# Two layers of ternary attention and a gated feed-forward: in the first block the gate and up matrices are rounded ahead of the down and output matrices

## The chip, the cores and the metric

The kernel runs on one core of a Trainium2 chip. The metric is device time in microseconds (us). The engines are called PE (TensorE, matmuls), PEld (its weight loads), DVE (VectorE), ACT (ScalarE), POOL (GpSimd) and SP (SyncE, which here issues all DMAs).

## The reference

The input x has 4 x 1024 rows of 256 channels. Each of two layers computes `xn = layernorm(x)`, `s = attention(xn)`, `g = silu(ffn(xn))` and `x = x + s * g`. What matters here is layer 0, whose matrices are ternary:

```
attention: gamma = max(mean(|w|), 1e-5);  w_eff = clip(round(w / gamma), -1, 1);  y = (x @ w_eff.T) * gamma   # wq, wk, wv, wo
ffn:       q(w) = clip(round(w / (mean(|w|) + 1e-8)), -1, 1)
           hidden = sigmoid(x @ q(w1).T) * (x @ q(w2).T);  out = hidden @ q(w3).T      # w1, w2: 704 x 256; w3: 256 x 704
```

w1 is called the gate matrix below, w2 the up matrix, w3 the down matrix and wo the output matrix. Layer 1 has full-precision matrices and a sparsified hidden layer; the change does not touch it.

## The kernel before, in words

**Stages.** Each layer is a `gate_pass` (layer norm, feed-forward, and the projections to q, k and v) followed by an `attention_pass`. The gate pass walks over 8 blocks of 512 rows. Within a block of layer 0 the chunks stand in the order `("h",0,0), ("qk",0), ("h",0,1), ("h",0,2), ("h",1,0), ("qk",1), ("h",1,1), ("v",), ("h",1,2)`. Below, h(k, half, m) is a hidden chunk of block k: 8 matmuls of PE (L807), four for gate and four for up, each with 512 columns; ACT's sigmoid (L533); DVE's product, called `hidden` (L656). qk(k, c) is 8 matmuls (L818), ACT's rounding to bfloat16 (L559) and DVE's remainders, `rest_qk` (L669, L672). v is 16 matmuls (L829). The products with the down matrix (`down(k, half)`, L844, 24 matmuls) run a block later, behind h(k+1, 0, 1) and h(k+1, 1, 1). `turn` (L776) transposes the normalised rows of the next block behind h(k, 1, 1).

**Who waits for whom.** Every engine runs a fixed list in order; semaphores tie them. PE has two pairs of PSUM banks for chunks, so a chunk's gate part waits for `gate_taken` of the chunk two before it, and its up part for `hid_done` of that chunk (for a qk chunk, `rest_done`). DVE does in each block also the layer norm of the next one: two halves of statistics (L210, L214, L216) ahead of h(k,0,0) and h(k,0,1), POOL's reciprocal deviation `rstd` (L468), and two pairs of `xn` (L222), one ahead of h(k,0,2), one behind it. POOL computes the low parts of the hidden values (`low_part`, L477) and of q and k (`low_qk`, L483), which read and write the same memory as DVE.

**Rounding the weights.** `TernaryWeights` does it for a list of matrices. ACT takes the sum of magnitudes of each (L158), one matmul with ones adds the partitions (L167; it waits until all matrices of the list are summed), DVE works out the thresholds (`vector_begin`, L173 to L177), and then rounds each matrix in two instructions: `tensor_scalar` (L192) and `scalar_tensor_tensor` (L195). Gate, up and down are 128 x 1536 each and are one list, `f0w`; q, k, v and the output matrix are 128 x 512 each and the other, `a0w`. `TernaryBegin` says where in the order of each engine the steps stand:

- DVE: thresholds of `f0w`; the first block's `low_xT` (L637); then gate, up, thresholds of `a0w`, q, k; behind h(0,0,0) v; behind h(0,0,1) down and output.
- PE: the sums of `f0w` (L167), `turn`, the sums of `a0w`, then a wait until gate and up are rounded, then block 0; ahead of qk(0,0) a wait for q and k, ahead of v one for v and ahead of down(0,0), in block 1, one for down.
- ACT: three magnitudes of `f0w`, the two halves of `take_xT` (L518), four of `a0w`, then block 0, whose first sigmoid loads a table.
- SP: x of block 0, gate, up, down, q, k, v, output, then x of block 1.

Of the kernel before, what the change touches and what calls it, by code (L numbers as in the profile page):

```python
# [29 lines left out]
P = 128  # L30
# [28 lines left out]
STACK = HG * T * 2  # L59
GATE_0 = {"x_in": 65536, "xn": 69632, "xT_0_0": 73728, "xT_1_0": 77824, "xT_0_1": 81920, "xT_1_1": 86016, "w": 90112,  # L60
          "up": 96256, "act_gate": 108544, "hid": 112640, "hT0": 124928, "hT1": 137216, "sig": 149504, "down": 153600,
          "rest": 159744, "parts": 163840, "v_out": 176128, "g_out": 184832, "up_raw": 0, "heads_raw": 37440}
# [62 lines left out]
class TernaryWeights:  # L125


    def __init__(self, nc, name, matrices, floor, eps, count, gammas, g0, scaled=False):
        starts = [sum(w for _, w, _ in matrices[:n]) for n in range(len(matrices))]
        self.nc, self.gammas, self.g0, self.n, self.scaled = nc, gammas, g0, len(matrices), scaled  # L130
        self.floor, self.eps, self.count = floor, eps, count
        self.pieces = [(dram, out, at, w) for at, (dram, w, out) in zip(starts, matrices)]
        self.width = sum(w for _, w, _ in matrices)
        self.columns = 2 * self.width + P + 3 * self.n
        self.loaded = [nc.alloc_semaphore(f"{name}_loaded{i}") for i in range(self.n)]
        self.summed = nc.alloc_semaphore(f"{name}_summed")
        self.totalled = nc.alloc_semaphore(f"{name}_totalled")
        self.gamma_step = nc.alloc_semaphore(f"{name}_gamma_step")
        self.below_done = nc.alloc_semaphore(f"{name}_below_done")
        self.parts_done = nc.alloc_semaphore(f"{name}_parts_done")  # L140

    def areas(self):
        w, n = self.width, self.n
# [20 lines left out]
    def tensor(self, pe):  # L164
        _, _, ones, sums, _, _ = self.areas()
        pe.wait_ge(self.summed, self.n + 1)
        self.nc.tensor.matmul(self.total[:, 0:self.n], ones, sums, start=True, stop=True).then_inc(self.totalled, 1)  # L167

    def vector_begin(self, dve):
        _, _, _, _, above, below = self.areas()  # L170
        gamma = self.gammas[:, self.g0:self.g0 + self.n]
        dve.wait_ge(self.totalled, 1)
# [55 lines left out]
class TernaryBegin:  # L228


    def __init__(self, up, heads):
        self.up, self.heads = up, heads

    def load(self, sp):
        self.up.load(sp)
        self.heads.load(sp)

    def scalar(self, act, stage):
        if stage == 0:
            self.up.scalar(act)  # L240
        else:
            self.heads.scalar(act)
            self.heads.scale_ready(act)

    def vector(self, dve, stage):
        if stage == 0:
            self.up.ones(dve)
            self.heads.ones(dve)
        elif stage == 1:
            self.up.vector_begin(dve)  # L250
        elif stage == 2:
            self.up.vector(dve, 0)
            self.up.vector(dve, 1)
            self.heads.vector_begin(dve)
            self.heads.vector(dve, 0)
            self.heads.vector(dve, 1)
        elif stage == 3:
            self.heads.vector(dve, 2)
        else:
            self.up.vector(dve, 2)  # L260
            self.heads.vector(dve, 3)

    def tensor(self, pe, stage):
        if stage == 0:
            self.up.tensor(pe)
        elif stage == 1:
            self.heads.tensor(pe)
            self.up.ready(pe, 2)
        elif stage == 2:
            self.heads.ready(pe, 2)  # L270
        elif stage == 3:
            self.heads.ready(pe, 3)
        else:
            self.up.ready(pe, 3)


def group_end(b, g):
# [59 lines left out]
def gate_pass(nc, place, layer, x_dram, g_dram, stack_dram, v_dram, begin, w_up_parts, w_down_parts, w_qkv_parts, kept,  # L337
# [311 lines left out]
    def vector(dve, late, beside):  # L649
# [75 lines left out]
        for k in range(BLOCKS):  # L725
            for n, chunk in enumerate(SEQ):
# [5 lines left out]
                else:  # L732
# [51 lines left out]
    def tensor(pe, heads_before, late, beside):  # L784
# [800 lines left out]
def build(nc, x, consts_dram, small_dram, ones_dram, a0_w, a0_wo, f0_up, f0_down, a1_w, a1_wo, f1_up, f1_down, out):  # L1585
# [20 lines left out]
    with ExitStack() as ctx:  # L1606
# [15 lines left out]
        flat_up = up[:].rearrange("p w k c m -> p w (k c m)")  # L1622
        flat_w = w[:].rearrange("p w k m -> p w (k m)")
        f0w = TernaryWeights(nc, "f0w", [(f0_up[:, 0:half], half, flat_up[:, 0]),
                                         (f0_up[:, half:2 * half], half, flat_up[:, 1]),
                                         (f0_down, 6 * D, down[:].rearrange("p c d -> p (c d)"))],
                             0.0, 1e-8, HID[0] * D, gammas, 6)
        a0w = TernaryWeights(nc, "a0w", [(a0_w[:, i * wide:(i + 1) * wide], wide, flat_w[:, i]) for i in range(3)]
                             + [(a0_wo, wide, wo0[:].rearrange("p c d -> p (c d)"))],
                             1e-5, 0.0, D * D, gammas, 0, scaled=True)  # L1630
        f0w.raw, a0w.raw = place("up_raw", [P, f0w.columns], F32)[:], place("heads_raw", [P, a0w.columns], F32)[:]
        f0w.total, a0w.total = kept.ps[:, 6], kept.ps[:, 7]
        gate_0 = gate_pass(nc, place, 0, x, g_dram[0], stack_dram[0], v_dram[0], TernaryBegin(f0w, a0w), [up], [down], [w],
                           kept, gammas[:, 4:5])
        heads_0 = attention_pass(nc, placed("a0", HEADS_0), 0, x, gate_0, g_dram[0], x1_dram, stack_dram[0], v_dram[0],
                                 ones_rows, [wo0], kept)
# [152 lines left out]
```

## Time and profile before

| | |
|---|---|
| median of three runs | 1622.4 us (1620.88 to 1622.73) |
| the profiled execution, its own time | 1614.49 us |
| its span, from first to last instruction | 1612.7 us |
| PE busy | 1491.4 us, 92% of the span |
| DVE, ACT, POOL busy | 78%, 58%, 30% |

The profiled execution is one run and some 8 us shorter than the median; durations come from it. Where an engine's row shows "[idle before <-releaser]", the idle time stood ahead of the row's first instruction and was ended by the one named. A row that ends in x8 merges eight instructions: the start of the first and the time that they took together.

### The profile page before, as it was taken

To read this page: it belongs to the slowest core of one execution; us is meant where nothing else is said; L and a number is where in the kernel's file an instruction comes from. 1 tells how busy PE (TensorE), PEld (TensorE's weight loads), DVE (VectorE), ACT (ScalarE), POOL (GpSimd) and SP (SyncE) were. 2 spreads that over 40 slices of the span, in tenths; PEclk is the share of its full clock that TensorE was granted. 3 is DMA by queue.
4 is the path that set the end of the run, shared out by engine and by line. 5 is a ranking of instruction groups with operands and counts; after the bars stand their busy time and mean duration, and the time that the engine had idled before them with its cause. 6 is when DMAs were issued, how large, how long until landed. Compare 5 with 4: busy or idle time off the path is not lost.

```text
span 1612.7 us, 52082 instructions
## 1 busy us (share of the span) xinstructions
PE 1491.4 (92%) x22426; PEld 966.3 (60%) x22426; DVE 1257.1 (78%) x1923; ACT 940.6 (58%) x1354; POOL 482.4 (30%) x647
## 2 busy tenths in 40 slices
PE   3999998999999999887999999985899999999996
PEld 3877775555555555446888888874455555555543
DVE  6665646898988988827888888886699898898861
ACT  4654453776776766673444444430477677676674
POOL 2454541235334344341000000000133433433434
PEclk9999998999999999999999999997799999999999
DMA  3468712433514425013122112235542451442401
GB/s 114 128 166 185 191 67 68 109 72 103 127 48 130 102 64 173 3 56 123 34 80 79 61 66 80 76 72 106 82 124 58 105 127 44 127 105 60 105 4 53
DMA packets 119973, 148.21 MB, mean 92 GB/s; under 512 B 10720, under 2 KB 92768, under 8 KB 119392
## 3 DMA queue, kind: packets, MB, share of 16 engines
q1 hardware_dynamic: 119744, 144.88, 34.6%
q8 instruction: 177, 2.90, 0.8%
q14 instruction: 52, 0.43, 0.1%
HBM read 93.19 MB, written 50.86 MB: 89 GB/s over the span
## 4 chain that ended last, share of the span: by engine, by line
PE 79%; DVE 12%; issue 3%; DMA 2%; ACT 2%; POOL 1%; SPq 0%; POOLq 0%; DVEq 0%; ACTq 0%
PE ps L1486 15%; PE ps L1528 14%; PE ps L1550 14%; PE ps L807 13%; PE ps L844 10%; DVE max_in L1378 5%; PE ps L818 4%; PE ps L1490 3%; PE ps L1464 3%; PE ps L829 2%; ACT a_probs L1350 1%; PE ps L1454 1%; PE ps L776 1%; DVE f_hT L477 1%; DVE f_beats L692 1%
## 5 line engine op out<-in xcount | busy, mean ns | idle before, releaser
L1378 DVE TENSOR_REDUCE max_in<-ps 128x2 f32<-128x1024 f32 (+3 forms) x768 | 702.6, 948 | 136.7 <-PE ps L1486 81.8
L1350 ACT ACTIVATE a_probs<-ps 128x1024 f32<-128x1024 f32 (+3 forms) x768 | 599.9, 809 | 268.7 <-PE ps L1528 265.8
L1486 PE MATMUL ps<-a_stack 96*32 96x512 bf16 (+5 forms) x5736 | 423.5, 331 | 30.4 <-DVE max_in L1378 18.8
L1528 PE MATMUL ps<-a_stack 99*32 99x512 bf16 (+3 forms) x6144 | 389.1, 330 | 10.0 <-DMA a_stack<-maxT 3.8
L1550 PE MATMUL ps<-a_probs,a_v 128*17 128x512 f32 (+3 forms) x3072 | 321.9, 492 | 2.7 <-ACT a_probs L1350 0.9
L1486 PEld LDWEIGHTS ps<-a_stack 96*32 96x32 bf16 (+1 forms) x5736 | 162.3, 97 | 236.7 <-issue 94.8
L807 PE MATMUL ps<-f_xT,f_up 128*128 128x512 f32 (+1 forms) x1152 | 289.8, 403 | 12.2 <-DVE f_xT L637 4.4
L1283 POOL TENSOR_SCALAR_AFFINE_SELECT a_probs<-a_probs 128x512 f32<-128x512 f32 x256 | 166.4, 650 | 379.1 <-ACT a_probs L1350 379.1
L807 PEld LDWEIGHTS ps<-f_xT,f_up 128*128 128x128 f32 (+1 forms) x1152 | 213.9, 189 | 67.6 <-DVE f_hid L656 6.7
L1490 PE MATMUL ps<-causal,ident_b 128*32 128x128 bf16 (+1 forms) x3820 | 216.0, 221 | 0.0
L1528 PEld LDWEIGHTS ps<-a_stack 99*32 99x32 bf16 x6144 | 134.6, 97 | 121.5 <-DVE max_in L1378 33.9
L844 PE MATMUL ps<-f_down,f_hT 128*128 128x256 f32 (+1 forms) x1152 | 159.5, 294 | 24.3 <-DVE f_hT L477 20.2
L844 PEld LDWEIGHTS ps<-f_down,f_hT 128*128 128x128 f32 (+1 forms) x1152 | 148.3, 195 | 36.8 <-DVE f_hT L477 23.0
L1490 PEld LDWEIGHTS ps<-causal,ident_b 128*32 128x32 bf16 (+1 forms) x3820 | 113.0, 98 | 49.0 <-issue 32.0
L533 ACT ACTIVATE f_act_gate<-ps 128x512 f32<-128x512 f32 x112 | 66.5, 594 | 93.8 <-PE ps L807 93.7
L656 DVE TENSOR_TENSOR f_hid<-ps,f_act_gate 128x512 f32<-128x512 f32 x112 | 76.7, 685 | 54.7 <-ACT f_act_gate L533 38.9
L1550 PEld LDWEIGHTS ps<-a_probs,a_v 128*17 128x17 f32 x3072 | 79.9, 97 | 60.0 <-issue 9.9
L468 POOL TENSOR_TENSOR rstd<-var_eps,minus_half 128x4 f32<-128x4 f32 x16 | 18.9, 1180 | 313.4 <-DVE var_eps L216 313.2
L539 ACT ACTIVATE f_mag<-f_hid 128x512 f32<-128x512 f32 x64 | 40.4, 631 | 108.7 <-DVE f_hid L656 97.6
L477 POOL TENSOR_TENSOR f_hT<-f_hid,f_hT 128x512 fp32r<-128x512 f32 (+1 forms) x48 | 62.0, 1294 | 81.3 <-ACT f_hT L546 81.1
L818 PE MATMUL ps<-f_xT,f_w 128*128 128x512 f32 x320 | 81.6, 401 | 4.7 <-DVE f_hid L656 4.7
L1251 POOL CAST max_parts<-max_tmp 128x32 bf16<-128x32 f32 x32 | 10.7, 334 | 215.4 <-DVE max_tmp L1389 215.4
(99 smaller groups left out, 1315.3 us busy)
## 6 DMA issues: line engine op xcount, KB each, us to landing
a_stack<-qk_parts SPq DMA_DIRECT2D x384, 128.0 KB
qk_parts<-f_parts SPq DMA_DIRECT2D x32, 768.0 KB, 5.9
values<-f_v_out SPq DMA_DIRECT2D x16, 544.0 KB, 4.3
a_v<-values SPq DMA_DIRECT2D x64, 136.0 KB, 2.8
gate<-f_g_out SPq DMA_DIRECT2D x16, 512.0 KB, 3.0
a_g_in<-gate SPq DMA_DIRECT2D x32, 256.0 KB, 3.8
f_x_in<-in_x SPq DMA_DIRECT2D x8, 512.0 KB, 4.9
a_x_old<-in_x SPq DMA_DIRECT2D x16, 256.0 KB, 2.9
```

The costliest lines, as they stand in the source:

```text
L477: ops.tensor_tensor(hT[1][0:w, half, m], hid[0:w, half, m], hT[0][0:w, half, m].bitcast(F32), ALU.subtract).then_inc(low_done, 1)
L656: nc.vector.tensor_tensor(hid[0:w, half, m], banks(k, ("h", half, m))[0:w, 1], act_gate[0:w, n % 2], ALU.mult).then_inc(hid_done, 1)
L807: ins = nc.tensor.matmul(out, w_up_parts[wp][:, which, ki, half * NCH + m, 0:w], xT[xp][k % 2][:, ki], start=(ki == 0 and c == 0), stop=(k ...
L818: ins = nc.tensor.matmul(out, w_qkv_parts[wp][:, w, ki, c * P:(c + 1) * P], xT[xp][k % 2][:, ki], start=(ki == 0 and n == 0), stop=(ki == ...
L844: ins = nc.tensor.matmul(ps_down[:, i // 2, (i % 2) * D:(i % 2 + 1) * D], hT[hp][0:w, half, m, i * P:(i + 1) * P], w_down_parts[wp][0:w, h ...
L1283: nc.gpsimd.affine_select(block_, block_, [[0, HG], [1, P]], ALU.is_ge, zero, base=0, channel_multiplier=-1).then_inc(masked, 1)
L1350: nc.scalar.activation(probs[:, at:at + 2, 0:w], pair_at(("E", no), w), ACT.Exp).then_inc(exp_done, 1)
L1378: nc.vector.tensor_reduce(max_in[:, gn % 2, piece, 2 * p:2 * p + 2, i], pair_at(("M", no), w), AX.X, ALU.max).then_inc(max_taken, 1)
L1486: ins = nc.tensor.matmul(out[c:c + strip], q_stack[g][0:PRODUCTS, head, i * P + c:i * P + c + strip], k_stack[g][0:PRODUCTS, head, piece * ...
L1490: ins = nc.tensor.matmul(out[c:c + strip, w - P:w], ident_b[:, c:c + strip], causal[:], start=False, stop=True, skip_group_check=True)
L1528: ins = nc.tensor.matmul(out[c:c + VW], k_stack[g][0:PRODUCTS + MAXROWS, head, j * P + c:j * P + c + VW], q_stack[g][0:PRODUCTS + MAXROWS, ...
L1550: ins = nc.tensor.matmul(ps_pv[h * VW:h * VW + VC, q0 - t * BANK:q0 - t * BANK + w], v[b % 2][:, j, g * HG + h], probs[:, (s * HG + h) % R ...
```

## The change

The list `f0w` keeps gate and up; down becomes a list of its own, `f0d`, with its own sums, ones matmul and thresholds. The order of the steps becomes:

- DVE: thresholds of `f0w`, gate; `low_xT`; up, thresholds of `a0w`, q, k; behind h(0,0,0) v; behind h(0,1,2), the last hidden chunk of block 0, thresholds of `f0d` and down; behind h(1,0,0) output.
- PE: the sums of `f0w`, `turn`, a wait until gate is rounded; the gate half of h(0,0,0); the sums of `a0w` and a wait for up; its up half. Ahead of v the sums of `f0d`.
- ACT: two magnitudes, `take_xT`, four of `a0w`, the one of `f0d`, then as before.
- SP: down is loaded behind the output matrix instead of ahead of q.

The two semaphores that counted the rounding's steps become one, as do two of the sums; DVE clears one more 128 x 128 area to ones at the start.

```
-        self.totalled = nc.alloc_semaphore(f"{name}_totalled")
-        self.below_done = nc.alloc_semaphore(f"{name}_below_done")
-        self.parts_done = nc.alloc_semaphore(f"{name}_parts_done")
+        self.rounded = nc.alloc_semaphore(f"{name}_rounded")
...
 class TernaryBegin:
+    DOWN_AT, OUT_AT = (0, 1, 2), (1, 0, 0)
...
     def load(self, sp):
         self.up.load(sp)
         self.heads.load(sp)
+        self.down.load(sp)
...
     def scalar(self, act, stage):
...
             self.heads.scalar(act)
+            self.down.scalar(act)
             self.heads.scale_ready(act)
...
         elif stage == 1:
             self.up.vector_begin(dve)
+            self.up.vector(dve, 0)
         elif stage == 2:
-            self.up.vector(dve, 0)
             self.up.vector(dve, 1)
             self.heads.vector_begin(dve)
             self.heads.vector(dve, 0)
             self.heads.vector(dve, 1)
-        elif stage == 3:
-            self.heads.vector(dve, 2)
-        else:
-            self.up.vector(dve, 2)
-            self.heads.vector(dve, 3)
+    def vector_between(self, dve, k, half, m):
+        if (k, half, m) == (0, 0, 0):
+            self.heads.vector(dve, 2)
+        if (k, half, m) == self.DOWN_AT:
+            self.down.vector_begin(dve)
+            self.down.vector(dve, 0)
+        if (k, half, m) == self.OUT_AT:
+            self.heads.vector(dve, 3)
...
         elif stage == 1:
-            self.heads.tensor(pe)
-            self.up.ready(pe, 2)
+            self.up.ready(pe, 1)
...
         elif stage == 3:
+            self.down.tensor(pe)
             self.heads.ready(pe, 3)
         else:
-            self.up.ready(pe, 3)
+            self.down.ready(pe, 1)
+    def tensor_between(self, pe):
+        self.heads.tensor(pe)
+        self.up.ready(pe, 2)
...
-                    if not sparse and k == 0 and half == 0 and m < 2:
-                        begin.vector(dve, 3 + m)
+                    if not sparse:
+                        begin.vector_between(dve, k, half, m)
...
             for which, full in ((0, gate_full), (1, up_full)):
+                if not sparse and (k, half, m, which) == (0, 0, 0, 1):
+                    begin.tensor_between(pe)
```

## Rows read from the trace of the kernel before

**Rows 1.** The page: granted clock in 40 slices; the chain's shares by engine.
```profile
PEclk9999998999999999999999999997799999999999
...
PE 79%; DVE 12%; issue 3%; DMA 2%; ACT 2%; POOL 1%; SPq 0%; POOLq 0%; DVEq 0%; ACTq 0%
```

**Rows 2.** The chain that ended last, 0 to 250 us: start, us, what.
```profile
22.80 3.78 PE ps L807 x8
26.58 2.28 PE ps L818 x8
...
45.01 0.87 PE ps L776 x8
...
47.79 3.67 PE ps L807 x16
...
63.43 1.84 PE ps L807 x8
```

**Rows 3.** Instructions of ACT in order of time, magnitudes of the weights.
```profile
9.85 1.48 ACT L158 ACTIVATE f_up_raw<-f_up_raw 128x1536 f32<-128x1536 f32 x1 [0.31 <-DMA f_up_raw<-in_f_up]
...
11.74 1.48 ACT L158 ACTIVATE f_up_raw<-f_up_raw 128x1536 f32<-128x1536 f32 x1 [0.32 <-DMA f_up_raw<-in_f_down]
```

**Rows 4.** Instructions of PE in order of time.
```profile
13.46 0.56 PE L167 MATMUL ps<-f_up_raw 128*128 128x3 f32 x2 [13.46 <-ACT f_up_raw L158]
...
39.91 2.08 PE L818 MATMUL ps<-f_xT,f_w 128*128 128x512 f32 x4 [4.71 <-DVE f_hid L656]
```

**Rows 5.** The rounding's lines on DVE, by form: min/median/max ns.
```profile
L192 DVE TENSOR_SCALAR f_heads_raw<-f_heads_raw x4: 477/486/1371, 23.4 to 35.6; 128x512 f32<-128x512 f32 x4
L192 DVE TENSOR_SCALAR f_up_raw<-f_up_raw x3: 1011/1011/1014, 17.1 to 32.0; 128x1536 f32<-128x1536 f32 x3
...
L195 DVE SCALAR_TENSOR_TENSOR f_w<-f_heads_raw x3: 751/751/754, 23.9 to 28.0; 128x512 fp32r<-128x512 f32 x3
L195 DVE SCALAR_TENSOR_TENSOR f_up<-f_up_raw x2: 1818/1819/1820, 18.1 to 20.9; 128x1536 fp32r<-128x1536 f32 x2
L195 DVE SCALAR_TENSOR_TENSOR f_down<-f_up_raw x1: 2604/2604/2604, 33.0 to 33.0; 128x1536 fp32r<-128x1536 f32 x1
L195 DVE SCALAR_TENSOR_TENSOR a_wo<-f_heads_raw x1: 1631/1631/1631, 37.0 to 37.0; 128x512 fp32r<-128x512 f32 x1
```

**Rows 6.** Instructions of DVE in order of time, 10 to 100 us.
```profile
14.05 0.16 DVE L173 TENSOR_SCALAR gammas<-ps 128x3 f32<-128x3 f32 x1 [3.36 <-PE ps L167]
...
15.71 1.47 DVE L637 TENSOR_TENSOR f_xT<-ps,f_xT 128x512 fp32r<-128x512 f32 x2 [1.23 <-ACT f_xT L518]
...
25.75 0.74 DVE L210 BATCH_NORM_STATS2 bn<-f_x_in 128x6 f32<-128x256 f32 x2
...
31.39 0.69 DVE L656 TENSOR_TENSOR f_hid<-ps,f_act_gate 128x512 f32<-128x512 f32 x1
...
39.18 0.68 DVE L656 TENSOR_TENSOR f_hid<-ps,f_act_gate 128x512 f32<-128x512 f32 x1
...
49.73 0.68 DVE L656 TENSOR_TENSOR f_hid<-ps,f_act_gate 64x512 f32<-64x512 f32 x1 [2.04 <-PE ps L807]
...
55.85 0.69 DVE L656 TENSOR_TENSOR f_hid<-ps,f_act_gate 128x512 f32<-128x512 f32 x1
57.03 2.55 DVE L222 TENSOR_SCALAR f_xn<-f_x_in,mv,rstd 128x256 f32<-128x256 f32 x2 [0.49 <-POOL rstd L468]
...
63.30 0.68 DVE L656 TENSOR_TENSOR f_hid<-ps,f_act_gate 128x512 f32<-128x512 f32 x1
```

**Rows 7.** Instructions of POOL in order of time.
```profile
49.93 1.29 POOL L477 TENSOR_TENSOR f_hT<-f_hid,f_hT 128x512 fp32r<-128x512 f32 x1 [1.47 <-ACT f_hT L546]
51.78 1.28 POOL L477 TENSOR_TENSOR f_hT<-f_hid,f_hT 128x512 fp32r<-128x512 f32 x1 [0.56 <-ACT f_hT L546]
```

**Rows 8.** Busy time in stretches: length, PE, PEld, DVE, ACT, POOL, clock, DMA.
```profile
40.00:44.00 4.00, 4.00 (x10) 3.13 (x11) 2.45 (x5) 0.86 (x2) 0.00 (x0) 0.50 0.47 105
50.42:63.98 13.56, 13.56 (x73) 11.67 (x71) 11.26 (x20) 7.98 (x14) 9.24 (x8) 1.00 0.22 75
```

More of the change, by code:

```diff
@@ L61 @@
           "up": 96256, "act_gate": 108544, "hid": 112640, "hT0": 124928, "hT1": 137216, "sig": 149504, "down": 153600,
-          "rest": 159744, "parts": 163840, "v_out": 176128, "g_out": 184832, "up_raw": 0, "heads_raw": 37440}
+          "rest": 159744, "parts": 163840, "v_out": 176128, "g_out": 184832, "up_raw": 0, "down_raw": 25152, "heads_raw": 38016}
 HEADS_0 = {"stack_0": 0, "stack_1": 16384, "stack_2": 32768, "stack_3": 49152, "probs": 65536, "v_1": 98304, "v_0": 188928,
@@ L166, in tensor @@
         pe.wait_ge(self.summed, self.n + 1)
-        self.nc.tensor.matmul(self.total[:, 0:self.n], ones, sums, start=True, stop=True).then_inc(self.totalled, 1)
+        self.nc.tensor.matmul(self.total[:, 0:self.n], ones, sums, start=True, stop=True).then_inc(self.summed, 1)
     def vector_begin(self, dve):
@@ L171, in vector_begin @@
         gamma = self.gammas[:, self.g0:self.g0 + self.n]
-        dve.wait_ge(self.totalled, 1)
+        dve.wait_ge(self.summed, self.n + 2)
         self.nc.vector.tensor_scalar(gamma, self.total[:, 0:self.n], 1.0 / self.count, self.floor,
@@ L192, in vector @@
         self.nc.vector.tensor_scalar(second[:, cols], raw[:, cols], below[:, i:i + 1], None,
-                                     ALU.is_lt).then_inc(self.below_done, 1)
-        dve.wait_ge(self.below_done, i + 1)
+                                     ALU.is_lt).then_inc(self.rounded, 1)
+        dve.wait_ge(self.rounded, 2 * i + 1)
         self.nc.vector.scalar_tensor_tensor(out, raw[:, cols], above[:, i:i + 1], second[:, cols],
-                                            ALU.is_gt, ALU.subtract).then_inc(self.parts_done, 1)
+                                            ALU.is_gt, ALU.subtract).then_inc(self.rounded, 1)
     def ready(self, engine, count):
-        engine.wait_ge(self.parts_done, count)
+        engine.wait_ge(self.rounded, 2 * count)
 def layer_norm(nc, dve, k, section, sems, bufs):
@@ L228, with __init__ @@
 class TernaryBegin:
-    def __init__(self, up, heads):
-        self.up, self.heads = up, heads
+    DOWN_AT, OUT_AT = (0, 1, 2), (1, 0, 0)
+    def __init__(self, up, heads, down):
+        self.up, self.heads, self.down = up, heads, down
     def load(self, sp):
@@ L248, in vector @@
             self.heads.ones(dve)
+            self.down.ones(dve)
         elif stage == 1:
             self.up.vector_begin(dve)
+            self.up.vector(dve, 0)
         elif stage == 2:
-            self.up.vector(dve, 0)
             self.up.vector(dve, 1)
@@ L1624, in build @@
         f0w = TernaryWeights(nc, "f0w", [(f0_up[:, 0:half], half, flat_up[:, 0]),
-                                         (f0_up[:, half:2 * half], half, flat_up[:, 1]),
-                                         (f0_down, 6 * D, down[:].rearrange("p c d -> p (c d)"))],
+                                         (f0_up[:, half:2 * half], half, flat_up[:, 1])],
                              0.0, 1e-8, HID[0] * D, gammas, 6)
+        f0d = TernaryWeights(nc, "f0d", [(f0_down, 6 * D, down[:].rearrange("p c d -> p (c d)"))],
+                             0.0, 1e-8, HID[0] * D, gammas, 8)
         a0w = TernaryWeights(nc, "a0w", [(a0_w[:, i * wide:(i + 1) * wide], wide, flat_w[:, i]) for i in range(3)]
@@ L1631, in build @@
         f0w.raw, a0w.raw = place("up_raw", [P, f0w.columns], F32)[:], place("heads_raw", [P, a0w.columns], F32)[:]
-        f0w.total, a0w.total = kept.ps[:, 6], kept.ps[:, 7]
-        gate_0 = gate_pass(nc, place, 0, x, g_dram[0], stack_dram[0], v_dram[0], TernaryBegin(f0w, a0w), [up], [down], [w],
+        f0d.raw = place("down_raw", [P, f0d.columns], F32)[:]
+        f0w.total, a0w.total, f0d.total = kept.ps[:, 6], kept.ps[:, 7], kept.ps[:, 6, P:2 * P]
+        gate_0 = gate_pass(nc, place, 0, x, g_dram[0], stack_dram[0], v_dram[0], TernaryBegin(f0w, a0w, f0d), [up], [down], [w],
                            kept, gammas[:, 4:5])
```

## The prediction, on record before the changed kernel was timed

> **What bounds the kernel now.** I read the page first. PE carries most of the chain that ended last [rows 1], so what counts is when PE gets its work. The change touches only the first two blocks of layer 0's gate pass, some 65 of 1612.7 us. I then read the chain for that stretch and the engines' instructions behind it.
>
> Two stretches there are not PE's. The first is the opening: PE begins its first hidden chunk at 22.80 [rows 2], when DVE has rounded gate and up. The second is a hole. Behind h(0,0,1), whose `hidden` begins at 31.39, DVE rounds down and output and comes to h(0,0,2) only at 39.18 [rows 6]; PE stands idle for 4.71 us until 39.91 [rows 4]. The hole costs twice. The granted clock is 0.50 over 40 to 44 us [rows 8], that is 1.2 GHz, and PE's four matmuls of 512 columns take 2.08 us there [rows 4] where eight take 1.84 later [rows 2].
>
> The opening is slow in the same way: h(0,0,0) takes 3.78 for eight, 0.47 each, the next eight 2.28 [rows 2]. At 0.47 and 0.23 that is about two slow ones and six fast, so PE reached its full rate near 27.5; it had worked without a gap since 22.80. (How the clock stood before is read from these durations.)
>
> Clean and disturbed costs of the rounding [rows 5]: a 1536-column matrix takes 1.01 and 1.82, together 2.8 us; a 512-column one 0.49 and 0.75, together 1.25. Beside POOL's work the down matrix's second step took 2.60, output's two 1.37 and 1.63. So one meeting with POOL costs 0.78 to 0.88.
>
> **The change, step by step.** I follow the three engines in absolute time; "h" ends are those of DVE's product unless PE is named.
>
> 1. *Sums.* ACT reads two matrices instead of three before PE may add: 11.74 - 9.85 = 1.89 us less [rows 3]. PE's 0.56 us ones matmul [rows 4] then ends near 12.1 and DVE's first threshold starts at 12.15, before 14.05 [rows 6]. The order of SP's loads only moves down behind q, k, v and output. Gate and up come first as before, the total is the same, and x of block 1 still comes last. If the moved load were late it would hold ACT, which sums down ahead of block 0's first sigmoid; ACT has until about 20 for it. I cost it at nothing.
>
> 2. *DVE to the first layer-norm statistics.* Before: 14.05 to 25.75, 11.7 us, of which 1.23 idle ahead of `low_xT` [rows 6]. Gate's rounding now fills that idle time, and `low_xT` runs in one piece, some 0.2 faster. So 12.15 + 11.7 - 1.4 = 22.5, which is 3.25 earlier. The adding of `a0w`'s sums stands in PE's list between the gate and the up half; up half, qk and all that follows are queued behind it. PE comes to it at 18.8, behind the four gate matmuls that start when `low_xT` ends at 16.9 and take 4 x 0.47. It is done at 19.4, and DVE wants it at 19.7: no wait, with 0.3 us of cover. Up is rounded at 19.7, the up half ends at 21.6.
>
> 3. *qk(0,0).* q and k are ready at 22.5. PE has stood still for 0.9 us, and for shorter times before. It begins this unbroken work at 22.5, nearly when it did before (22.80), so I take the same moment, near 27, for the rise to 2.4 GHz. Then qk(0,0) takes 3.8 and ends at 26.4, before 28.86 [rows 2]. Bound from the other side: at full rate 1.84, but then DVE sets the pace (v's rounding ends at 25.1), so 1.2 us is all that could be had.
>
> 4. *To h(0,0,1).* From the end of qk to the end of that product it was 32.08 - 28.86 = 3.2 us, through ACT and DVE, the same work after. End: 29.6, 2.5 earlier.
>
> 5. *The hole.* Nothing is rounded here any more. What is late next is the layer norm: in block 1, from the end of the same product (55.85 + 0.69 = 56.54) POOL's deviation and two `xn` beside POOL take until 57.03 + 2.55 = 59.58, 3.04 us [rows 6]. So h(0,0,2) begins at 32.7 and ends at 33.35, before 39.86. PE gets there at 33.2 and hardly waits. The second pair of `xn` meets one operation of POOL: about 1.35. h(0,1,0) ends at 35.4.
>
> 6. *End of block 0.* PE: up half of h(0,1,1) 0.92, `turn` and v 2.78 (45.01 to 47.79 [rows 2]), and the new ones matmul, 0.56 [rows 4], in PE's list ahead of v: 39.7. Before it was 47.79, so 8.1 earlier. About half of this is the clock that no longer falls. The product of h(0,1,2) ends at 42.3 instead of 50.41 [rows 6].
>
> 7. *The work comes back.* Behind that product DVE now has three small thresholds (about 0.45) and down. Queued behind them are the statistics of block 2, h(1,0,0), then output, `rest_qk`, h(1,0,1), two pairs of `xn` with h(1,0,2) between, and h(1,1,0), all of which PE waits for. Clean, down is 2.8. But POOL has two low parts here [rows 7]: 49.93 and 51.78, with the shift 41.8 and about 43.6, the first running when down's first step is due, the second asking between its steps. I add a part of a meeting (0.3) and a full one (0.85): 0.45 + 2.8 + 1.15 = 4.4. Bounds: 3.3 with no meeting, 5.0 with two whole ones. Output stands behind h(1,0,0), where POOL waits for block 2's variance, which DVE computes later: 1.25, bound above by the 3.0 of the row that met POOL twice.
>
> 8. *What of it shows.* From 50.42 to 63.98, the end of h(1,1,0), it was 13.56 us with DVE busy 11.26 [rows 8], so idle for 2.3. Of this 0.49 is POOL's deviation [rows 6], which stays; 1.8 goes. DVE: 42.3 + 13.56 - 1.8 + 4.4 + 1.25 = 59.7, before 63.98: 4.3 earlier. PE started its up half of h(1,1,1) at 63.43 + 0.92 = 64.35, 0.37 after that product, and will now start it at once: 4.6 us earlier. PE waits twice in block 1, about 1.5 us for h(1,0,0) and 2 us for h(1,1,0); both are shorter than the hole, and I take the clock as staying up. From there 4 us of `down`, then v, give DVE its cushion back, and PE is bound by itself as before; the rest of the kernel moves as a whole.
>
> On rule and row: [rows 5] show steps longer by 0.78 to 0.88 beside POOL. The Trainium skill ("SBUF — State Buffer", SBUF: two separate sides) has the pair of ports shared by VectorE and GpSimd as an exclusive lock, held for a whole instruction. The trace agrees as far as it goes. By that rule a low part of 1.29 us could stop both of down's steps, and down's place beside two low parts speaks against the change: 2 x 1.29 would be 5.8 instead of my 4.4, and the gain 3.2; it is among the rivals.
>
> **Sum.** 4.6 us off the profiled execution's own 1614.49 gives 1609.9. The three timed runs lie 7.9 higher at 1622.4, and I carry the difference over unchanged: 1617.8, that is 0.28% less. A measurement of this kernel can tell about 0.2%, 3.2 us, from no change.
>
> **The rivals.**
> - *As worked out*, gain 3.3 to 5.5: 51%.
> - *The clock comes up sooner in the opening* (PE's gaps do not hold it down): step 3 gives 1.2 more, 5.8 us, 1616.6. For: the gaps are 1 us, shorter than the hole. Against: nothing in the trace shows it rising over gaps. 14%, and the sign is the same.
> - *Each of down's steps waits for a whole low part*, 1.29 twice [rows 7] on its clean 2.8 and the thresholds: 5.8, gain 3.2, 1619.2, on the very bound. For: both low parts fall where down stands. Against: the longest meeting seen cost 0.88 [rows 5]. 8%, half of it on either side. (This is what the page's rule comes to.)
> - *The rounding is given back in full.* Down takes 5.0 and output 3.0, as when both met POOL: 2.35 more than my sum, gain 2.2, 1620.2, no change that can be told. For: the hole's own rows. Against: POOL has nothing to do behind h(1,0,0). 11%.
> - *The clock stays low through block 0*, because PE is fed in pieces from 17 to 23 us. Each further matmul of 512 columns costs 0.24 more; 38 run between 27 and the end of h(0,1,1), 9.1 us in all, of which DVE hides nearly nothing, and `turn` and v add 2. The gain is gone when some 19 of them are slow, that is when the clock rises only after 36 us; with all of them slow the time is about 1628. For: after the hole the clock was still 0.50 over 40 to 44 us, with PE busy throughout [rows 8]. Against: from 22.5 PE has no gap over 0.2 us. 4% for slower, 3% for a part that ends as no change.
> - *The later stages do not simply move.* PEclk falls again near slices 30 and 31 [rows 1], where idle stretches meet the clock. An earlier start can put other matmuls under the low clock: four us at 0.50 with PE busy cost 2 of them. One such stretch leaves 2.6, inside 0.2%; three or more make it slower, 1623. As likely it gains. 5% for no change, 4% for slower.
>
> **Numbers.** Faster by over 0.2%: 51 + 14 + 4 = 69%. No change: 4 + 11 + 3 + 5 = 23%. Slower: 4 + 4 = 8%. The range reaches from 1614.0 (the sooner clock and a low stretch saved later) to 1621.8 (given back in full, and half a low stretch more).
>
> **What would show it.** The first matmul of L807 at 16.9 with four alone, up's at 19.8, qk(0,0) at 22.5. No idle of PE over 0.5 us between 23 and 39, and clock 1.00 from 27 on. Down's two steps (L192, L195) behind 42.3, at some 1.3 and 2.7. Idle of PE ahead of the up halves of h(1,0,1) and h(1,1,1), 1.5 and 2 us. The end of h(1,1,1) on PE at 60.7 instead of 65.27. I am wrong if the clock falls in block 1, if down or output take over 5 and 2 us, or if the 4.6 are not found at the span's end.

## The result: 1609.5 us, a gain beyond the range that was given

| | median, us | runs |
|---|---|---|
| before, beside it | 1620.88 (1619.35 to 1622.73) | 5 |
| changed | 1609.5 (1607.84 to 1613.05) | 5 |
| ratio | 0.9934, 95% interval 0.9915 to 0.9953 | |

The kernel is faster, by 0.66% in this measurement. The forecast was 1617.8, the range 1614.0 to 1621.8. The gain was to be 4.6 us and was 11.4 by these medians; further measurements, below, put it near 7. The profiled execution of the changed kernel took 1612.91 us, only 1.6 less than the profiled one of before, so neither pair alone tells the size.

The lines have new numbers: L807 is now L822, L818 is L833, L829 is L844, L844 is L859, L776 is L789, L656 is L669, L637 is L650, L222 is L220, L192 and L195 are L190 and L193, L477 is L490, L1486 is L1501. The page of the changed kernel, beside [rows 1]: PE is still most of the chain.

```profile
PE 77%; DVE 12%; issue 3%; DMA 2%; ACT 2%; POOL 1%; SPq 1%; POOLq 0%; DVEq 0%; ACTq 0%
```

The chain that ended last of the changed kernel (start, us, what), beside [rows 2]:

```profile
22.47 3.49 PE ps L833 x8
...
38.83 1.85 PE ps L822 x8
...
57.62 1.19 PE ps L822 x4
58.81 0.87 PE ps L789 x8
```

qk(0,0) ends at 25.96, where it ended at 28.86. The last chunk of block 0 starts at 38.83 instead of 47.79. PE begins the `turn` of block 2 at 58.81; before, h(1,1,1) ended and `turn` began at 63.43 + 1.84 = 65.27. That is a lead of 6.46 us. This moment is the last that the change touches directly, and I use it below as "the lead".

Between 38.83 and 58.81 the changed kernel's PE needs 19.98 us where before's needed 17.48 (47.79 to 65.27). So the 8.96 us that it was ahead at the last chunk of block 0 shrink by 2.50: one wait of 1.94, and twice 0.28 by which four matmuls that follow a wait or a near wait take 1.19 instead of 0.91.

PE of the changed kernel in order of time, beside [rows 4]:

```profile
16.71 2.04 PE L822 MATMUL ps<-f_xT,f_up 128*128 128x512 f32 x4 [2.92 <-DVE f_xT L650]
...
19.40 2.08 PE L822 MATMUL ps<-f_xT,f_up 128*128 128x512 f32 x4 [0.42 <-DVE f_up L193]
...
32.80 1.19 PE L833 MATMUL ps<-f_xT,f_w 128*128 128x512 f32 x4 [0.48 <-DVE f_hid L669]
...
47.16 1.19 PE L822 MATMUL ps<-f_xT,f_up 128*128 128x512 f32 x4 [1.94 <-DVE f_hid L669]
...
56.53 2.29 PE L822 MATMUL ps<-f_xT,f_up 128*128 128x512 f32 x8
```

The gate half starts alone and the up half follows. The hole of 4.71 us is 0.48. The work that comes back makes PE wait 1.94 ahead of the up half of h(1,0,1); at h(1,1,1), in the last row, there is no wait worth a mark. Over 40 to 44 us the clock is 1.00, where it was 0.50 in [rows 8]:

```profile
40.00:44.00 4.00, 4.00 (x19) 3.21 (x18) 3.12 (x6) 2.57 (x5) 2.46 (x2) 1.00 0.90 305
```

DVE, beside [rows 6], and POOL's low parts, beside [rows 7]:

```profile
12.02 0.16 DVE L171 TENSOR_SCALAR gammas<-ps 128x2 f32<-128x2 f32 x1 [2.07 <-PE ps L165]
...
22.34 0.75 DVE L208 BATCH_NORM_STATS2 bn<-f_x_in 128x6 f32<-128x256 f32 x2
...
32.07 0.68 DVE L669 TENSOR_TENSOR f_hid<-ps,f_act_gate 128x512 f32<-128x512 f32 x1
...
40.77 0.68 DVE L669 TENSOR_TENSOR f_hid<-ps,f_act_gate 64x512 f32<-64x512 f32 x1 [1.86 <-PE ps L822]
41.38 0.14 DVE L171 TENSOR_SCALAR gammas<-ps 128x1 f32<-128x1 f32 x1
...
41.81 1.28 DVE L190 TENSOR_SCALAR f_down_raw<-f_down_raw 128x1536 f32<-128x1536 f32 x1
43.12 2.73 DVE L193 SCALAR_TENSOR_TENSOR f_down<-f_down_raw 128x1536 fp32r<-128x1536 f32 x1
45.77 0.74 DVE L208 BATCH_NORM_STATS2 bn<-f_x_in 128x6 f32<-128x256 f32 x2
...
55.01 1.96 DVE L220 TENSOR_SCALAR f_xn<-f_x_in,mv,rstd 128x256 f32<-128x256 f32 x2
56.89 0.68 DVE L669 TENSOR_TENSOR f_hid<-ps,f_act_gate 128x512 f32<-128x512 f32 x1
```

```profile
40.97 1.29 POOL L490 TENSOR_TENSOR f_hT<-f_hid,f_hT 128x512 fp32r<-128x512 f32 x1 [1.29 <-ACT f_hT L559]
42.83 1.41 POOL L490 TENSOR_TENSOR f_hT<-f_hid,f_hT 128x512 fp32r<-128x512 f32 x1 [0.56 <-ACT f_hT L559]
```

From thresholds to the statistics down cost 45.77 - 41.38 = 4.39 us; the step said 4.4. It met both low parts: the first of them ended 0.45 us after down's first step began, the second 1.12 us after down's second step began.

### The profile page after: what moved, and what is told of

Same layout as the page of the kernel before. It is cut to its first block, busy times and chain, and to the rows that moved or that the text cites. A ratio compares the mean times of both kernels' runs of the same rounds, so it can differ in the third digit from the quotient of the medians.

```text
span 1611.2 us, 52089 instructions
## 1 busy us (share of the span) xinstructions
PE 1492.6 (93%) x22428; PEld 965.2 (60%) x22428; DVE 1258.0 (78%) x1927; ACT 940.5 (58%) x1354; POOL 480.9 (30%) x647
## 4 chain that ended last, share of the span: by engine, by line
PE 77%; DVE 12%; issue 3%; DMA 2%; ACT 2%; POOL 1%; SPq 1%; POOLq 0%; DVEq 0%; ACTq 0%
PE ps L1501 15%; PE ps L1543 14%; PE ps L1565 14%; PE ps L822 12%; PE ps L859 9%; DVE max_in L1393 5%; PE ps L833 4%; PE ps L1505 3%; PE ps L1479 3%; PE ps L844 2%; ACT a_probs L1365 1%; PE ps L1469 1%; DVE f_hT L490 1%; DVE f_beats L705 1%; PE ps L789 1%
## 5 line engine op out<-in xcount | busy, mean ns | idle before, releaser
L1501 PE MATMUL ps<-a_stack 96*32 96x512 bf16 (+5 forms) x5736 | 423.0, 330 | 33.7 <-DVE max_in L1393 20.9
L1501 PEld LDWEIGHTS ps<-a_stack 96*32 96x32 bf16 (+1 forms) x5736 | 161.4, 97 | 242.6 <-issue 95.7
L822 PE MATMUL ps<-f_xT,f_up 128*128 128x512 f32 (+1 forms) x1152 | 289.6, 402 | 13.6 <-DVE f_xT L650 7.3
L822 PEld LDWEIGHTS ps<-f_xT,f_up 128*128 128x128 f32 (+1 forms) x1152 | 213.0, 189 | 69.5 <-DVE f_hid L669 9.8
L859 PE MATMUL ps<-f_down,f_hT 128*128 128x256 f32 (+1 forms) x1152 | 158.9, 293 | 24.3 <-DVE f_hT L490 20.2
L859 PEld LDWEIGHTS ps<-f_down,f_hT 128*128 128x128 f32 (+1 forms) x1152 | 147.7, 194 | 37.0 <-DVE f_hT L490 23.0
L669 DVE TENSOR_TENSOR f_hid<-ps,f_act_gate 128x512 f32<-128x512 f32 x112 | 76.6, 684 | 52.0 <-ACT f_act_gate L546 36.9
L833 PE MATMUL ps<-f_xT,f_w 128*128 128x512 f32 x320 | 84.7, 413 | 1.5 <-DVE f_w L193 1.0
L490 POOL TENSOR_TENSOR f_hT<-f_hid,f_hT 128x512 fp32r<-128x512 f32 (+1 forms) x48 | 62.2, 1298 | 79.0 <-ACT f_hT L559 78.9
L1266 POOL CAST max_parts<-max_tmp 128x32 bf16<-128x32 f32 x32 | 10.7, 335 | 217.9 <-DVE max_tmp L1404 217.9
```

The costliest lines, as they stand in the source:

```text
L490: ops.tensor_tensor(hT[1][0:w, half, m], hid[0:w, half, m], hT[0][0:w, half, m].bitcast(F32), ALU.subtract).then_inc(low_done, 1)
L669: nc.vector.tensor_tensor(hid[0:w, half, m], banks(k, ("h", half, m))[0:w, 1], act_gate[0:w, n % 2], ALU.mult).then_inc(hid_done, 1)
L822: ins = nc.tensor.matmul(out, w_up_parts[wp][:, which, ki, half * NCH + m, 0:w], xT[xp][k % 2][:, ki], start=(ki == 0 and c == 0), stop=(k ...
L833: ins = nc.tensor.matmul(out, w_qkv_parts[wp][:, w, ki, c * P:(c + 1) * P], xT[xp][k % 2][:, ki], start=(ki == 0 and n == 0), stop=(ki == ...
L859: ins = nc.tensor.matmul(ps_down[:, i // 2, (i % 2) * D:(i % 2 + 1) * D], hT[hp][0:w, half, m, i * P:(i + 1) * P], w_down_parts[wp][0:w, h ...
L1501: ins = nc.tensor.matmul(out[c:c + strip], q_stack[g][0:PRODUCTS, head, i * P + c:i * P + c + strip], k_stack[g][0:PRODUCTS, head, piece * ...
```

## The experiments

Three questions: is the size 4.6, 6.5 or 11; do the two parts add; and what happens to the lead behind block 2. Ratios are to the kernel before measured beside it, with 95% intervals. "Mean" is over all the runs of the kernel in that measurement. "Turn" is where PE's row of `turn` starts (L776 before; rows start 0.16 ahead of the chain's piece).

| kernel | turn, us | mean, us (runs) | ratio |
|---|---|---|---|
| before | 65.11 | by measurement: 1621.0 (5), 1617.7 (30), 1618.7 (20), 1617.5 (18) | |
| before_again | 65.26 | 1617.1 (12) | 0.9991, 0.9976 to 1.0007 |
| after | 58.65 | 1610.3 (5) | 0.9934, 0.9915 to 0.9953 |
| after_again | 58.74 | 1610.7 (7) | 0.9958, 0.9929 to 0.9988 |
| after_third | 58.51 | 1611.0 (7) | 0.9946, 0.9926 to 0.9966 |
| after_fourth | 59.96 | 1611.9 (12) | 0.9965, 0.9943 to 0.9988 |
| opening_only | 62.32 | 1613.6 (12) | 0.9975, 0.9955 to 0.9995 |
| places_only | 59.93 | 1613.5 (12) | 0.9974, 0.9958 to 0.9990 |
| before_hole_busy | 62.19 | 1611.6 (7) | 0.9956, 0.9937 to 0.9975 |
| before_early_stack | 63.88 | 1619.0 (12) | 1.0000, 0.9984 to 1.0016 |
| after_early_stack | 58.64 | 1610.6 (8) | 0.9949, 0.9925 to 0.9974 |
| gap_only | 56.49 | 1607.9 (6) | 0.9934, 0.9911 to 0.9956 |
| gap_stack2 | 56.09 | 1606.7 (6) | 0.9922, 0.9903 to 0.9942 |
| both_better | 56.03 | 1606.0 (6) | 0.9914, 0.9891 to 0.9938 |

Four measurements of the changed kernel give 31 runs, mean 1611.2 (1604.6 to 1621.4). The kernel before and its copy have 85, mean 1618.0 (1609.2 to 1626.0). The difference is 6.8 us, with a 95% interval of 5.2 to 8.4 from redrawing the runs (they are taken as independent; the means of the kernel before differ by up to 3.5 us from one measurement to another, so the true interval is somewhat wider).

The lead, too, is a number of one pair of traces. Up to the turn of block 2 three traces run the kernel before (before, its copy and before_early_stack, whose edit comes later): 65.11, 65.26 and 63.88. Five run the changed one: 58.65, 58.74, 58.51, 59.96 and 58.64. The means lie 5.9 us apart, single pairs 3.9 to 6.8.

**Controls.** No edit.

> The kernel before, unchanged, for a second trace and as a control of the times. Theory A (two opening savings worth 6.5 us, the rest is the first stack load): the ratio to before is 1.000 within 0.2%; where its execution takes 1619 us or more, PE waits about 2 us or more at block 3 for the first stack load, near 101 us, and the clock falls there; where it takes about 1614.5, it does not wait. Theory B (the change is worth over 10 us by itself and the profile of before was a lucky one in some other place): the trace of a 1620 us execution shows no wait there, and its extra 6 us stand elsewhere.

> The changed kernel, unchanged, for a second trace and as a control. Theory A: executions fall into two groups, near 1608 and near 1613; PE's turn of block 2 begins at 58.8 us in each; in the 1608 group PE does not wait for the stack load at block 3, in the 1613 group it waits 2.4 us and the clock falls. Theory B: turn of block 2 begins at 58.8 in each, the difference stands elsewhere. Ratio to before 0.993 within 0.2% either way.

Neither theory stood in full. The lead was there again, but times are spread over 13 to 17 us in both kernels, not in two groups. The copy of before was 1621.97 us in its profiled execution and 1614.49 in the first. In the copy PE's first chunk begins 0.8 us earlier (21.98 against 22.80), and that is gone again by 28.5 us, since its matmuls took the slow 0.47 us for longer. From there to 99 us the two traces agree within 0.2 us. What parts them is small waits that grow. PE of the copy (idle time ahead of the row in brackets):

```profile
101.88 0.23 PE L1486 MATMUL ps<-a_stack 96*128 96x128 bf16 x1 [0.94 <-DMA a_stack<-in_ones]
...
174.21 0.62 PE L1486 MATMUL ps<-a_stack 96*128 96x512 bf16 x2 [3.05 <-DVE max_in L1378]
```

and the clock over 172 to 180 us, in the copy:

```profile
172.00:180.00 8.00, 5.79 (x19) 4.51 (x20) 5.41 (x6) 2.10 (x4) 1.13 (x1) 0.79 0.67 140
```

against the same stretch of the first execution, with PE busy throughout:

```profile
172.00:180.00 8.00, 8.00 (x46) 6.45 (x45) 4.33 (x6) 4.41 (x8) 3.52 (x3) 1.00 1.09 193
```

Between 132 and 180 us the copy fell back by 3.6 us (ACT's same instructions stand 1.2 us later at 132 and 4.8 at 180). The rows of DVE ahead of the wait show where it comes from. The second pair of `xn` takes 1.10 us in the first execution and 3.15 in the copy, beside POOL's low parts:

```profile
169.01 1.10 DVE L222 TENSOR_SCALAR f_xn<-f_x_in,mv,rstd 128x256 f32<-128x256 f32 x2
```

```profile
170.13 3.15 DVE L222 TENSOR_SCALAR f_xn<-f_x_in,mv,rstd 128x256 f32<-128x256 f32 x2
```

That is 2.05 us more, and PE's wait for DVE grew from 1.05 to 3.05.

In the changed kernel's two traces the like happens at block 3: PE waits 2.37 us in the one and 1.54 in the other for the first stack load; in the first the clock falls to 0.64 over the next four us, and at 117 us that execution is 5.2 us behind the other. Of this 0.7 is the later load, 1.4 is the fallen clock, 1.6 a longer wait for DVE in the same block (2.91 against 1.31) and 1.3 the clock again behind it.

```profile
96.69 0.23 PE L1501 MATMUL ps<-a_stack 96*128 96x128 bf16 x1 [2.37 <-DMA a_stack<-in_ones]
```

```profile
96.00:100.00 4.00, 3.31 (x12) 2.48 (x12) 0.91 (x2) 0.69 (x1) 0.02 (x1) 0.64 1.09 386
```

**The two parts alone.**

```
 # opening_only, against the changed kernel
-    DOWN_AT, OUT_AT = (0, 1, 2), (1, 0, 0)
+    DOWN_AT, OUT_AT = (0, 0, 1), (0, 0, 1)
 # and PE adds down's sums behind those of a0w, ahead of the wait for up
 # places_only, against the kernel before: down stays in f0w
...
+        if (k, half, m) == (0, 1, 2):
             self.up.vector(dve, 2)
+        if (k, half, m) == (1, 0, 0):
             self.heads.vector(dve, 3)
```

> Of the change only the opening: gate and up are a list of their own, gate first, but down and output are rounded behind h(0,0,1) as before. Savings add (theory A): the qk chunk of block 0 ends 2.9 us earlier than before (25.95 instead of 28.86), the hole behind h(0,0,1) stays at 4 to 5 us with the clock falling in it, and the turn of block 2 begins 2.9 us earlier than 65.27, at 62.4. Ratio 0.998. Rival (the opening's lead is lost in the hole, since the clock's return does not move with it): turn of block 2 at 64 to 65, ratio 1.000.

> Of the change only the places: the kernel before with down rounded behind h(0,1,2) and output behind h(1,0,0), its opening unchanged. Theory A: the hole is gone (PE idle under 1 us), no fall of the clock before 70 us, PE waits about 2 us in block 1, and the turn of block 2 begins 3.6 us earlier than 65.27, at 61.7. Ratio 0.997 to 0.998 by the savings alone; if the first stack load decides between groups 5 us apart, it lies anywhere from 0.994 to 1.000. By my prediction's own terms the place alone was to give 1.7 us (4.6 less the opening's 2.9), turn at 63.6.

The lead of the opening was 2.8 us, as expected, the hole 4.62 us; the ratio says 4 us, 1 to 7. PE of opening_only, the hole:

```profile
37.62 2.07 PE L833 MATMUL ps<-f_xT,f_w 128*128 128x512 f32 x4 [4.62 <-DVE f_hid L669]
```

The lead of the places was 5.2, more than both figures I had given; in this execution PE's first chunk began 0.6 us earlier than in before's, which no edit explains (in the five traces with before's opening it begins at 21.80 to 22.80, and before's is the latest). PE of places_only:

```profile
35.00 1.19 PE L821 MATMUL ps<-f_xT,f_w 128*128 128x512 f32 x4 [0.50 <-DVE f_hid L659]
...
48.44 1.20 PE L810 MATMUL ps<-f_xT,f_up 128*128 128x512 f32 x4 [1.24 <-DVE f_hid L659]
```

The hole is gone and one wait of 1.24 stands in block 1; the second of the prediction does not. The two means lie 4.1 and 4.2 us under before's measured beside them, 8 together against 6.8 for the whole: the parts add within what the runs can tell. The leads are 2.8 and 5.2, also 8, against 6.5 in the trace of both; of the 1.5 too much, 0.6 is that earlier start and 0.7 the shorter wait (1.24 instead of 1.94).

**The clock's part in the hole.**

```
+                if not sparse and (k, c, w) == (0, 1, 1):
+                    for _ in range(36):
+                        nc.tensor.matmul(ps_down[:, 0, 256:512], w_qkv_parts[0][:, 0, 0, 0:P], xT[0][0][:, 0, 0:256],
+                                         start=True, stop=True)
```

> The kernel before, with 36 matmuls of 256 columns that nobody reads, put where PE stands idle for 4.7 us behind the first half of qk(0,1). They take about 4.4 us at the full rate, so the qk half behind them starts when it did. Theory (half of what the hole cost is the clock that falls in it): no fall of the clock before 60 us, PE's next 8.5 us of work is done in some 6, and the turn of block 2 begins 2 to 2.4 us earlier than in before. Rival (the hole costs its idle time alone, the slow matmuls behind it are hidden by DVE): the turn of block 2 does not move.

As expected in the trace. PE with the added work (L816 is the filler), and the clock over 40 to 44 us:

```profile
34.00 4.47 PE L816 MATMUL ps<-f_xT,f_w 128*128 128x256 f32 x36
39.09 1.20 PE L822 MATMUL ps<-f_xT,f_w 128*128 128x512 f32 x4 [0.62 <-DVE f_hid L656]
```

```profile
40.00:44.00 4.00, 4.00 (x28) 3.59 (x27) 2.41 (x5) 3.37 (x7) 1.58 (x2) 1.00 0.76 186
```

The four matmuls behind the hole take 1.20 instead of 2.08, and `turn` stands 2.9 us earlier, of which 0.7 is again an earlier start (22.11 instead of 22.80). So the fallen clock alone cost about 2.2 us. A count that does not depend on the start says the same: from the second half of qk(0,1) to `turn` PE takes 2.85 us here, and 4.93, 5.27 and 4.87 in the three traces that run the kernel before, 2.0 to 2.4 more.

The time says more, 5.9 us under before measured beside it (3.7 to 8.2 by redrawing). The trace gives no cause in the stretch that was edited: PE waits 3.43 us for the first stack load in block 3, at 266.41 it stands 5.2 us behind before's trace at the same matmul (261.21), and yet this execution ends 0.8 us ahead of before's (1613.68 against 1614.49). What it won stands in later stages, which the edit does not touch.

**Is it the stack load?** SP issues the first stack load ahead of the x load of the same block (for layer 0, all blocks), in both kernels:

```
 # the part for layer 0
-            if k + 2 < BLOCKS:
-                load_x(sp, k + 2, x_stored)
             beside(sp, k)
+            if k + 2 < BLOCKS:
+                load_x(sp, k + 2, x_stored)
```

> The kernel before, with SP issuing each of layer 0's stack loads ahead of the x load of the same block instead of behind it. Theory A (the arrival of the first stack load, which PE reaches with nothing to spare in block 3, decides a good part of the spread and of what a saving in the opening is worth): the load is issued some 10 us earlier, PE never waits for a_stack, no fall of the clock between 90 and 130 us, median 2 to 5 us under before (ratio 0.997 to 0.999). Rival (the load's arrival is noise of no weight): ratio 1.000, same spread of about 13 us.

> The changed kernel with the same edit of SP's order. Theory A: PE does not wait for a_stack, the lead of about 6.4 us over the kernel before at block 2 is still there at 250 us; ratio to before_early_stack 0.996 (6.5 us), ratio to before 0.993 to 0.995. Rival (the change is worth more by itself, 10 us): ratio to before_early_stack 0.993.

The theory fell. PE no longer waits for the stack in block 3, and nothing is won: 0.3 us more than before, 0.6 us less than after, both inside their errors. The first execution of before had no such wait over 0.4 us, its copy one of 0.94, the changed kernel four of 0.68 to 2.37. What is saved comes back in the same block, where PE waits for DVE. PE of before_early_stack, its one row between 95 and 120 us with an idle time; in before this wait was 1.42:

```profile
114.58 0.28 PE L1491 MATMUL ps<-a_stack 96*128 96x256 bf16 x1 [2.93 <-DVE max_in L1383]
```

The rows of DVE ahead of it say why. The two pairs of `xn` in before, then in before_early_stack:

```profile
109.93 1.73 DVE L222 TENSOR_SCALAR f_xn<-f_x_in,mv,rstd 128x256 f32<-128x256 f32 x2
...
112.17 1.10 DVE L222 TENSOR_SCALAR f_xn<-f_x_in,mv,rstd 128x256 f32<-128x256 f32 x2
```

```profile
108.53 2.67 DVE L222 TENSOR_SCALAR f_xn<-f_x_in,mv,rstd 128x256 f32<-128x256 f32 x2
...
111.72 1.67 DVE L222 TENSOR_SCALAR f_xn<-f_x_in,mv,rstd 128x256 f32<-128x256 f32 x2
```

Together they take 2.83 us and 4.34, and the waits are 1.42 and 2.93. In all fourteen traces of this document PE's wait here is the time of the two pairs less 1.40 or 1.41 us; the pairs take 2.72 to 4.36. So this wait is set by how the pairs fall against POOL's work, which runs over the same time. With the stack load early it is 2.93 or 2.95 in all four traces that have it. No run here changes POOL's work alone, so that POOL is the cause is argued from the rows.

The ratio between the two is one more measurement of the change: 1610.6 - 1619.0 = -8.4 us, 6.0 to 10.7.

> The changed kernel, unchanged, for a third trace and more times: the size of the change. Theory A: ratio to before 0.996 (6.5 us), times between 1604 and 1621; its lead at block 2 is 6.4 us again, and what is left of it at 130 us depends on how long PE waited for the stack load in block 3. Rival: ratio 0.993 as in the first five.

> The changed kernel, unchanged, for the size of the change. The lead at block 2 is 6.4 to 6.8 us again; mean 6.5 to 7.5 us under before's of the same call, ratio 0.9955. Rival (the change is worth 10 us): ratio 0.9935.

The third has the lead again, and its mean is 7.7 under before's. The fourth is 5.6 under. Its trace has a turn at 59.96, 1.3 late, so the lead of 6.4 to 6.8 that I expected was 5.15. The wait in block 1 that is 1.94 in the changed kernel's first trace is 1.93 here, and this time the clock falls behind it, over 48 to 52 us:

```profile
47.26 1.23 PE L822 MATMUL ps<-f_xT,f_up 128*128 128x512 f32 x4 [1.93 <-DVE f_hid L669]
48.29 4.54 PE L859 MATMUL ps<-f_down,f_hT 128*128 128x256 f32 x24
```

```profile
48.00:52.00 4.00, 4.00 (x21) 3.91 (x21) 3.49 (x11) 1.23 (x2) 0.99 (x2) 0.57 0.00 0
```

`down` takes 4.54 there instead of 3.03. An equal wait brings the clock down in one of the changed kernel's four traces and not in the others. The Trainium skill ("TensorE: Matmul & The Clock Gate", What's actually happening) says of the clock's rise that its moment depends on when the first matmul falls. These traces show a fall, of which that sentence does not speak; they agree in kind, in that the same wait has either outcome. That the timing of the wait decides is not shown by a run.

**Down in DVE's idle time.** The last experiments follow from the 1.86 us that DVE stands idle ahead of the product of h(0,1,2):

```
-        if (k, half, m) == self.DOWN_AT:
-            self.down.vector_begin(dve)
-            self.down.vector(dve, 0)
+    def vector_ahead(self, dve, k, half, m):
+        if (k, half, m) == self.DOWN_AT:
+            self.down.vector_begin(dve)
+            self.down.vector(dve, 0)
...
+                    if not sparse:
+                        begin.vector_ahead(dve, k, half, m)
                     hidden(k, half, m)
```

> after_early_stack, with down's thresholds and rounding ahead of the product of h(0,1,2) instead of behind it, where DVE had 1.9 us idle. If DVE's idle time takes part of it and only one low part of POOL is met: the two steps take about 1.0 and 1.8 us, PE waits 0.9 us for the product of h(0,1,2), not at all for that of h(1,0,0), and the turn of block 2 begins near 57.5 instead of 58.8. Rival (the product is late by all of it): PE waits 2 us or more, turn at 58.8 or later. Median 1 us under after_early_stack.

> The changed kernel with down's thresholds and rounding ahead of the product of h(0,1,2) and SP's order left as it is. The turn of block 2 begins at 56.2, 2.6 us earlier than in the changed kernel. If a lead at block 2 is worth itself at the end, its mean is 2.6 us under the changed kernel's, ratio to before 0.994; if the stack load's place had a part in both_better's gain, less than that: 1 us, ratio 0.995 or above.

> gap_only with the stack load ahead of the x load in block 2 alone; from block 3 on x goes first again, so that DVE has its rows in time. If the early stack load of all blocks gave its gain back because x came late behind it, PE waits here neither for a_stack nor over 1.5 us for max_in in block 3, and the mean is 1 to 3 us under gap_only's. Rival (these waits are slack of other waits): same as gap_only.

both_better has the early stack load too, gap_stack2 has it in block 2 alone. DVE and PE of gap_only:

```profile
39.53 1.25 DVE L190 TENSOR_SCALAR f_down_raw<-f_down_raw 128x1536 f32<-128x1536 f32 x1
40.81 1.82 DVE L193 SCALAR_TENSOR_TENSOR f_down<-f_down_raw 128x1536 fp32r<-128x1536 f32 x1
42.54 0.68 DVE L671 TENSOR_TENSOR f_hid<-ps,f_act_gate 64x512 f32<-64x512 f32 x1
```

```profile
42.66 1.98 PE L837 MATMUL ps<-f_xT,f_w 128*128 128x512 f32 x8
44.47 1.98 PE L826 MATMUL ps<-f_xT,f_up 128*128 128x512 f32 x8
46.29 3.04 PE L863 MATMUL ps<-f_down,f_hT 128*128 128x256 f32 x24
```

Down's second step is clean now, 1.82 instead of 2.73, and PE waits nowhere in block 1; the 0.9 us that I expected ahead of qk(1,0) are not there either, since the first half of that chunk does not need the product. The 1.86 us of idle time hold about half of the work: the product of h(0,1,2) starts 1.8 us later than in the changed kernel (42.54 against 40.77), and no PE work waited for it. POOL:

```profile
41.29 3.75 POOL L492 TENSOR_TENSOR f_hT<-f_hid,f_hT 128x512 fp32r<-128x512 f32 x2 [1.34 <-ACT f_hT L561]
```

Of these two low parts the first, which began while down's second step ran, took 2.50 us; the other took 1.30. The lead over the changed kernel is 2.2 to 2.6 us. Where both were measured side by side, gap_only is 4.0 us under the changed kernel (0.8 to 7.3) and gap_stack2 5.2 (2.5 to 8.0); the difference between the two, 1.2, is not resolved. gap_stack2's expectation for block 3 failed: PE waited 2.93 us for `max_in` and not under 1.5, with the pairs of `xn` at 2.67 and 1.67 as above. both_better has the lowest mean, 1606.0, 12.7 under before beside it (9.7 to 15.6) and 4.6 under after_early_stack (1.3 to 7.8), where I expected 1; its turn came at 56.03 and not at 57.5. All three beat both kernels.

## Why the prediction was wrong

**The direction and the mechanism stood.** Of my steps: (1) first threshold 12.02, said 12.15. (2) Statistics at 22.34, said 22.5. (3) qk(0,0) ended at 25.96, said 26.4. (4) The product of h(0,0,1) ended at 29.19, said 29.6. (5) The product of h(0,0,2) began at 32.07, said 32.7. (6) h(0,1,2) on PE began at 38.83, said 39.7, and its product ended at 41.45, said 42.3. (7) Down 4.39, said 4.4; output clean, said so. The clock stayed up through block 0. One reading was off without harm to the sum: step 6 puts about half of its 8.1 us down to the clock, and before_hole_busy gives the clock 2.2 of the 8.96 measured. The rule of the exclusive lock did not give 5.8: down's two steps were 0.27 and 0.91 longer than clean. But the low parts had partly run when the steps came, and what was left of each, 0.45 and 1.12 us by the rows, bounds the loss. In gap_only the second step was ahead of POOL and lost nothing, and POOL's low part took 1.21 longer, with 1.34 of the step left when it began. The Trainium skill ("SBUF — State Buffer", Who interferes with whom) states that whoever starts first holds the shared ports for its whole instruction and the other waits. These traces agree with it within some 0.2 us; I had used it wrongly, by a whole low part for each step.

**What failed in the working: step 8.** In terms of PE, the 4.6 us were 8.1 from step 6 less two waits of 1.5 and 2. Measured were 8.96, less 2.22 for the first wait and its restart, less 0.28 for the second: 6.46. The second wait, for the product of h(1,1,0), is the term that failed, by 1.7 us; the other two, 0.9 more and 0.7 less, nearly cancel. "DVE: 42.3 + 13.56 - 1.8 + 4.4 + 1.25 = 59.7": the product of h(1,1,0) ended at 57.57. Some 0.85 us came from the steps ahead, as above: the second pair of `xn` and the ones matmul (0.12 on the chain, not 0.56) were cheaper. Of the other 1.3, 0.9 is the meeting with POOL: the second pair of `xn` in block 1 took 1.96 us, where the whole of before's 13.56 us, which I took over, holds a pair that took 2.88. DVE had no idle time left ahead of the pair and began it 0.47 us before POOL's low parts, where before it began 0.06 ahead of them and ran beside both. (The last 0.4 is spread over several rows.) I had treated such meetings as a constant of the stretch, and they depend on who comes first. With the product there at 57.57, PE, which came to it at 57.60, did not wait.

**What failed in the number: the Sum.** "I carry the difference over unchanged: 1617.8". The median of three that I started from, 1622.4, lies 4.4 us above the mean of 85 runs, 1618.0. And "a measurement of this kernel can tell about 0.2%" took the closeness of three runs for the spread: single runs of the same kernel go from 1609 to 1626. Between 1617.8 and 1609.5 lie 8.3 us:

- 4.4: the level of before (1622.4 against 1618.0)
- 2.2: the effect itself, 6.8 instead of 4.6; in the first pair of traces 1.9 of it is in the lead of blocks 0 and 1, in the means of the traces (5.9) 1.3
- 1.7: the five runs' median against the mean of 31 (1609.5 against 1611.2)

Less than a third of the miss is in the mechanism; the rest is the scatter of a few runs. The 11.4 us of the first medians were not reproduced in any of three later measurements (7.0, 7.7 and 5.6 by the means). The rival "the later stages do not simply move" was true for single executions, several us either way; over many runs the gain, 6.8 us (5.2 to 8.4), is about the size of the lead, 5.9 to 6.5.

**What stays open.** Why before_hole_busy gains 5.9 us with a lead of 2.9, if it does; what sets how long the first stack load takes, after whose arrival executions part; and whether POOL's work, moved or shortened, would take PE's waits for DVE away.

## What to carry to other kernels

Ask for the spread before the size: three close runs say little where a kernel has waits that sit at the edge, and a median of three should be given some us of doubt of its own. Work moved off a hole is cheapest in idle time of its own engine: here the idle time held half of the work, and the rest delayed an instruction that nobody yet waited for. Where the rows of two engines lengthen each other, as those of DVE and POOL do here, the time of an instruction is not a constant that a shift carries along; ask which of the two comes first after the shift. A hole on TensorE costs what stands behind it too: of the hole's cost here about 2.2 us were the clock.

## What the runs showed of the hardware that I had not expected

- Two executions of one program agree within 0.2 us from 28 to 99 us and then part by 7.5 us, through waits of 1 to 3 us behind which the clock falls or does not.
- The same wait of 1.93 to 1.94 us left the clock up in one trace and brought it down in another (0.57 over the next four us), worth 1.3 us.
- An edit that removed a DMA wait of up to 2.4 us won nothing: with it PE's wait for DVE in the same block is 2.93 or 2.95 us, without it 1.31 to 2.93.
- The same pair of `xn` instructions took from 0.72 to 3.15 us, by how it fell against POOL's work, and PE's wait in block 3 followed the two pairs to 0.01 us in fourteen traces.
